# Copying scan end states on VectorE in place of GpSimd in a selective-scan block

**Profile.** How to read it: one execution, slowest core, us unless ns; L and a number is a source line. 1 busy time by engine, 2 the same in 40 slices (tenths; PEclk the granted TensorE clock), 3 DMA queues, 4 the chain that set the end, 5 groups by cost and what they waited for, 6 DMA issues and landing times. The chain is left out here.

```text
span 1319.3 us, 39452 instructions; the slowest of 8 cores (1312.0 to 1319.3 us)
## 1 busy us (share of the span) xinstructions
PE 971.6 (74%) x16950; PEld 731.3 (55%) x16950; DVE 1109.4 (84%) x984; ACT 955.2 (72%) x1371; POOL 1034.5 (78%) x365
## 2 busy tenths in 40 slices
PE   5985026787878686768678787877887878789775
PEld 2331015675767575656566665666666656665463
DVE  2980047999999899999999899998999999996877
ACT  3448116888878697978888887987897978797234
POOL 0000049999999999999999999999999999973204
PEclk9999558899989899999999988998999999899866
DMA  3129985748484847575766868576666787511001
GB/s 73 36 64 290 292 172 128 166 95 175 92 167 97 160 108 168 118 147 119 140 118 151 165 119 162 134 156 125 150 152 150 160 141 153 103 37 34 1 1 48
DMA packets 133460, 167.12 MB, mean 127 GB/s; under 512 B 99654, under 2 KB 101414, under 8 KB 132006
## 3 DMA queue, kind: packets, MB, share of 16 engines
q1 hardware_dynamic: 132422, 154.12, 54.8%
q10 hardware_dynamic: 864, 10.49, 2.4%
HBM read 132.56 MB, written 31.98 MB: 125 GB/s over the span
## 5 line engine op out<-in xcount | busy, mean ns | idle before, releaser
L758 POOL TENSOR_TENSOR u<-dtx,reps 128x2048 f32<-128x2048 f32 x192 | 881.1, 4659 | 15.8 <-DMA reps<-rows 13.6
L806 DVE TENSOR_TENSOR_SCAN arena<-dA,state,u 128x1024 f32<-128x1024 f32 x288 | 657.4, 2330 | 32.9 <-POOL u L758 22.9
L926 PE MATMUL pT<-ident,arena 128*128 128x128 f32 x3072 | 482.2, 304 | 150.4 <-ACT hT L863 74.5
L857 ACT ACTIVATE dA<-dt,Aneg 128x1024 f32<-128x1024 f32 x384 | 431.6, 1124 | 162.9 <-DVE arena L806 135.0
L926 PEld LDWEIGHTS pT<-ident,arena 128*128 128x128 f32 x3072 | 405.5, 197 | 216.0 <-ACT hT L863 99.9
L863 ACT ACTIVATE hT<-pT 128x512 f32<-128x512 f32 x768 | 417.5, 595 | 54.4 <-PE pT L926 53.6
L939 PE MATMUL ybank<-hT,arena 128*32 128x64 f32 x12288 | 282.9, 229 | 125.8 <-ACT hT L863 91.3
L939 PEld LDWEIGHTS ybank<-hT,arena 128*32 128x32 f32 x12288 | 204.3, 113 | 195.1 <-ACT hT L863 125.7
L806 DVE TENSOR_TENSOR_SCAN arena<-dA,u 128x1024 f32<-128x1024 f32 x96 | 213.6, 2272 | 62.7 <-POOL u L758 60.8
L747 POOL TENSOR_TENSOR dtx<-dt,x 128x1024 f32<-128x1024 f32 x48 | 118.0, 2459 | 168.6 <-DMA x<-xs 168.6
L788 DVE TENSOR_TENSOR arena<-pmask,ccol 128x512 f32<-128x512 f32 x128 | 80.8, 672 | 6.0 <-PE ybank L939 5.9
(11 more groups left out here) (149 smaller groups left out, 560.2 us busy)
## 6 DMA issues: line engine op xcount, KB each, us to landing
reps<-rows SPq DMA_DIRECT2D x256, 256.0 KB, 8.0
dt<-dts SPq DMA_DIRECT2D x96, 256.0 KB, 5.1
x<-xs SPq DMA_DIRECT2D x96, 256.0 KB, 5.5
ytok<-yout SPq DMA_DIRECT2D x144, 64.0 KB, 3.5
dts<-arena ACTq DMA_DIRECT2D x4, 2048.0 KB, 28.2
yprev<-ytok SPq DMA_DIRECT2D x96, 64.0 KB, 4.3
xs<-reps SPq DMA_DIRECT2D x8, 384.0 KB, 3.0
xs<-arena SPq DMA_DIRECT2D x2, 1536.0 KB, 12.8
```

The source lines that it names most:

```text
L758: nc.gpsimd.tensor_tensor(u[:, P % UP, :, :], dtx2[:, X % 2, :].unsqueeze(1).broadcast_to([128, 2, SEG]), reps[:, rep_slot(step, j), :, :] ...
L806: nc.vector.tensor_tensor_scan(h[:, G % HQ, np, turn], dA[:, U % 2, turn], u[:, U // 2 % UP, U % 2, turn], state[:, col:col + 1] if step % ...
L857: nc.scalar.activation(dA[:, U % 2, :], dt2[:, X % DT_RING, :], ACT.Exp, scale=keep["Aneg"][:, col:col + 1]).then_inc(exp_done, 1)
L926: last = nc.tensor.transpose(pT[:, n % 2, m * 128:(m + 1) * 128], quad[:, 4 * b + m:NP * SEG:TB], keep["ident"][:, :])
```

**Old kernel.**

| | before |
|---|---|
| time, median of 3 runs | 1322.33 us (1321.32 to 1325.1) |
| time of the profiled execution | 1321.05 us |
| its span, slowest core (core 2) | 1319.3 us |
| spans of the eight cores | 1312.0 to 1319.3 us |
| busy: PE, DVE, ACT, POOL | 74%, 84%, 72%, 78% |
| stretch 260 to 1180 us (920 us): VectorE busy | 871 us |
| the same stretch: GpSimd busy | 918 us |

**Computes.**

```python
def step(hs, inp):
    xt, dt, Bt, Ct = inp
    dA = jnp.exp(dt[..., None] * As)
    hs = hs * dA + (dt * xt)[..., None] * Bt[:, :, None, :]
    y = jnp.einsum('bkdn,bkn->bkd', hs, Ct)
    return (hs, y)
h0 = jnp.zeros((b, K, d, n), xs.dtype)
_, ys = lax.scan(step, h0, (...))
```

**Modification.** The end states of a quad are copied by VectorE, behind the second scan of the quad after it. A scan that starts from a state waits for that state's copy; the last four quads are not copied.

```diff
@@ gpsimd
-            def keep_states(G):
-
-                end = 0 if backwards(G // SQ) else SEG - 1
-                first = (G % SQ) * NP
-                pool.wait_ge(scan_done, (G + 1) * NP)
-                nc.gpsimd.tensor_copy(state[:, first:first + NP], h[:, G % HQ, :, end]).then_inc(kept, 1)
-
             make_dtx(0)
             for P in range(PAIRS):
                 X, j = divmod(P, 4)
                 make_u(P)
-                if P % 2 == 0 and P >= 4:
-                    keep_states(P // 2 - 2)
                 if j == 2 and X + 1 < TILES:
                     make_dtx(X + 1)
@@ vector, scan
                     need(dve, tr_mm, (G - HQ + 1) * BANKS)
-                    need(dve, kept, G - HQ + 1)
                 if np % 2 == 0:
                     dve.wait_ge(u_done, U // 2 + 1)
                 dve.wait_ge(exp_done, U + 1)
+                if step % NSEG:
+                    dve.wait_ge(kept, G - SQ + 1)
                 nc.vector.tensor_tensor_scan(...)
@@ vector
+            def keep_states(G):
+
+                end = 0 if backwards(G // SQ) else SEG - 1
+                first = (G % SQ) * NP
+                dve.wait_ge(scan_done, (G + 1) * NP)
+                nc.vector.tensor_copy(state[:, first:first + NP], h[:, G % HQ, :, end]).then_inc(kept, 1)
+
             for U in range(UNITS):
                 scan(U)
+                if U % NP == 1 and NP <= U < UNITS - NSEG * NP:
+                    keep_states(U // NP - 1)
                 statistics_behind(U)
```

**Effect.** Run time went up by 6.4%.

| | before | after |
|---|---|---|
| time, median of 4 runs | 1322.09 us (1321.32 to 1325.1) | 1407.40 us (1405.09 to 1410.97) |
| ratio to before | | 1.0643, 95% interval 1.0615 to 1.0672 |
| time of the profiled execution | 1321.05 us | 1410.97 us |
| its span, slowest core | 1319.3 us (core 2) | 1409.2 us (core 1) |
| spans of the eight cores | 1312.0 to 1319.3 us | 1391.7 to 1409.2 us |

The change makes the kernel 85 us slower. Ratios and their intervals leave out the few executions in which the cores of one die ran longer at a lower granted clock, while medians include them.

The account below looks back on a forecast made before the run. GpSimd was taken to bound the scans between 260 and 1180 us. Waiting behind dtx, plain copying and used-up VectorE idle time gave 103 + 18 - 49 = 72 us more, or 1395 us, range 1335 to 1530.

Parts of the forecast that it names:

- The direction and the mechanism: Slower, chance 0.84: VectorE's SBUF-to-SBUF state copy waits for GpSimd's running instruction, as the gate's multiplies did (3.32 against 1.21 us).
- Waiting: Scans, 260 to 1180 us: the 2.47 us dtx stays in the way of every second copy, 45 x 2.3 = 103 us.
- The rule behind it: A state copy on VectorE waits for the end of whatever GpSimd is running; most copies fall between two u.
- the loss of the race against the next u: Much slower extreme: u wins against the copy each time, 90 x 4.5 us less the idle time, 1680 us.
- Plain copying: VectorE in the scans: the copies themselves add about 90 x 0.2 = 18 us.
- Idle time: VectorE, idle for 49 of the 920 us of scans, mostly waiting for u, has those 49 us used up.
- The gain on the other side: GpSimd in the scans: taking 90 copies away frees at most 90 x 0.15 = 13 us of its time.

**Why the kernel is slower, and where the prediction held.**

**Main cause.** A copy of four numbers from SBUF to SBUF on VectorE has to wait for GpSimd's multiplies, u (4.6 us each) and once per tile dtx (2.4 us). On the eight cores 366 of 728 copies took more than half a microsecond, and each of them ended 0.02 to 0.04 us after one of these multiplies. On the slowest core the 91 copies took 157 us instead of the 14 us that they take when nothing holds them (0.149 us each, measured with the state in PSUM and nothing else changed: 1321 us against 1329 us for the kernel before beside it, ratio 0.9944, where the change as made is at 1.0643). VectorE had about 57 us of idle time for them, and the rest lengthened the phase by some 90 us in the profile.

**The direction and the mechanism** were read from a case later in the trace of before, the normalisation's tensor_scalar beside the gate's multiply (3.32 us for a group of four that otherwise takes 1.21 us). That step held, for so small and strided a copy too. The Trainium skill ("VectorE: DVE Perf Modes", section "What auto-detection actually checks") has the engine take its mode 2×_2P when a single source and the destination are in SBUF, with outermost dimensions that are both even or equal (here four elements each); the measured 0.149 us with a PSUM destination beside 1.725 us with one in SBUF agrees.

**The time** was forecast at 1395 us and measured at 1407.40 us, out of 103 us of waiting behind dtx, 18 us of plain copying and 49 us of idle time used up. Taken by term:

- Waiting: about one copy per dtx was to be delayed, 45 of 2.3 us. On the slowest core 47 copies are delayed, but they take 146 us in place of 103. This is the term that was too small.
- The rule behind it, that a copy goes on when the instruction then running on GpSimd ends, is the step that failed. Ten copies of the slowest core were held through a whole further u as well, nine of them for 7.0 us or more. The prediction had waits as long as a u only at the start, and the loss of the race against the next u only as an extreme (every copy, 1680 us); it was lost some of the time, about 10 x 4.57 = 46 us by that core's count. Without these the delayed copies would have taken some 100 us. What decides the race stays open.
- That dtx stands in the way was right in effect: with dtx cut to 8 columns the copies fell to 54 us and the change cost about 38 us instead of 85. In detail it was otherwise than described: only 18 of the 47 delayed copies met the dtx itself, and they waited 1.6 us on average; the other 29 met a u, most of them one that runs late behind a dtx. That these two kinds together come so near to 103 us is in part luck.
- Plain copying: 18 us were forecast for all 90; the 44 undelayed copies took 10.8 us, about 0.25 us each, and 27 of them waited for the last moments of a u.
- Idle time: 57 us used up, where 49 us were counted in the middle stretch alone.

**The gain on the other side** was put at 13 us at most (0.15 us of GpSimd's time per copy). With the waiting taken away by the PSUM destination the move is worth 0.6% (0.3 to 0.9%), about 7 us. So the move itself was sound; the destination of the copy cost some twelve times what the move brought ((1.0643 - 0.9944) against 0.0056, whose interval is 0.0028 to 0.0085).

**What to carry to other kernels.**

Moving a small operation to an engine with idle time is priced by what it waits for there, and another operation with the same kind of operands, beside the same neighbour, shows that price in the trace of before. Where GpSimd multiplied nearly without a break, a VectorE copy between two SBUF places was paid in GpSimd instructions (1.725 us on average), not in elements; giving it a PSUM destination (0.149 us) removed the wait at next to no cost to the scans that read the state. What shifts the ends of the neighbour's instructions decided here how many copies were caught: with dtx cut short the copies took 54 us in place of 157.

**What the runs showed of the hardware.**

The end of the running GpSimd instruction does not bound the wait. On core 5 of the kernel after a copy came in the first of three u in a row and was held until all three had ended (VectorE, then GpSimd):

```profile
226.12 11.43 DVE L827 COPY state<-arena 128x4 f32<-128x4 f32 x1
```

```profile
223.96 13.56 POOL L758 TENSOR_TENSOR u<-dtx,reps 128x2048 f32<-128x2048 f32 x3
```

It ended at 237.55 us, the last u at 237.52 us. The Trainium skill ("SBUF — State Buffer", section "Who interferes with whom") says that whoever issues first gets the shared pair for the whole instruction. These times agree for the u that was running when the copy came; for the two behind it they agree only if those count as issued before the copy, which no run here shows. In the same kernel another copy, from 649.15 us on core 1, took 0.28 us and got in ahead of a dtx whose inputs had landed 23 us before.

A scan is as fast with its start state in PSUM as in SBUF within 0.4%: 2334 ns beside 2325 ns in the kernel after.
